# Another order for the instructions of four engines: the body of the layer loop spread over four sequences instead of two

### What is the reference?

```
for i in range(DEPTH):
    x = attn_layer(shift_tokens(x), Wqkv[i], q_scale[i], k_scale[i], Wo[i]) + x
    x = ffn_layer(shift_tokens(x), ln_g[i], ln_b[i], W1[i], b1[i], W2[i], b2[i]) + x

attn_layer:  q, k, v = split(x @ Wqkv); q = l2norm(q)*qs; k = l2norm(k)*ksc; rotary(q), rotary(k)
             softmax(8 * q k^T over the own and the previous window) v, then @ Wo
ffn_layer:   xn = layernorm(x)*g + bln; a, gate = split(xn @ W1 + b1); (a * gelu(gate)) @ W2 + b2
```

### Which lines change?

The four lists are replaced by others with the same calls. Each loop has `NJ + 9` passes instead of `NJ + 1`, since the job numbers in a body are shifted further: PE's body now holds steps of jobs `n-1` (call it a), `n-2` (b), `n-3` (c) and `n-4` (d). ACT's body is the same cut later (`n-3` to `n-5`), DVE's `n-4` to `n-7`, POOL's `n-7` to `n-9`. The lists of `read_out` are rewritten for the new order; the other waits, the buffers, the SP list and every operation stay.

The diff, cut to some of the lines that the text below speaks of:

```diff
         def layers_pe(e):
             e.wait_ge(sg("idents"), 1)
-            for n in range(NJ + 1):
...
-                centre_x(e, n - 1, [("a_y", n - 1, 3), ("a_v", n, 1), ("v_gated2", n - 2), ("v_gated0", n - 2), ("a_gelu", n - 2), ("v_xnf", n - 2)], [("a_v", n, 1), ("v_fin", n - 2), ("v_gated1", n - 2), ("a_gelu", n - 2), ("v_xnf", n - 2)])
-                variance(e, n - 1)
-                turn_p(e, n, 0, [("v_sub", n, 1), ("a_o", n - 1, 3), ("a_pt", n - 1, 3)])
-                project_rows(e, n, 2, 1, [("a_turned1", n, 1), ("v_sin1", n, 1)])
-                weigh(e, n, 0, [("a_pt", n, 0), ("v_sub", n, 1), ("a_o", n - 1, 3)])
-                gates01(e, n - 1, [("v_xnf", n - 1), ("a_y", n - 1, 3), ("a_v", n, 1), ("v_gated2", n - 2), ("v_gated0", n - 2), ("a_gelu", n - 2)], [("v_xnf", n - 1), ("a_v", n, 1), ("v_fin", n - 2), ("v_gated1", n - 2), ("a_gelu", n - 2)])
+            for n in range(NJ + 9):
...
+                centre_x(e, n - 3, [("a_v", n - 2, 1), ("a_y", n - 3, 3), ("v_gated2", n - 4), ("v_gated0", n - 4), ("a_gelu", n - 4), ("v_xnf", n - 4)], [("a_v", n - 2, 1), ("v_gated1", n - 4), ("a_gelu", n - 4), ("v_fin", n - 5), ("v_xnf", n - 4)])
+                turn_qk(e, n - 2, 3, 1, [("v_sin1", n - 1, 0), ("a_turned1", n - 2, 2)])
+                turn_qk(e, n - 2, 3, 0, [("v_sin0", n - 1, 0), ("a_turned0", n - 2, 2)])
+                variance(e, n - 3)
+                scores(e, n - 2, 2, [("a_o", n - 2, 0), ("a_pt", n - 2, 0), ("v_sub", n - 2, 1)])
...
         def layers_dve(e):
-            for n in range(NJ + 1):
...
+            for n in range(NJ + 9):
...
+                maximum(e, n - 6, 3)
+                subtract(e, n - 6, 3)
+                sum_exp(e, n - 6, 2)
...
         def layers_pool(e):
-                if n % NSEQ == 6 and n // NSEQ + 1 < DEPTH:
-                    prepare(e, n // NSEQ + 1)
-                normalise(e, n - 1, 3, 0)
-                add_rope(e, n, 0, 0)
...
+                if n >= 7 and (n - 7) % NSEQ == 6 and (n - 7) // NSEQ + 1 < DEPTH:
+                    prepare(e, (n - 7) // NSEQ + 1)
+                add_rope(e, n - 8, 2, 0)
+                refine_root(e, n - 8, 2)
+                normalise_p(e, n - 9, 3)
+                normalise(e, n - 8, 2, 1)
```

More of the change, by code:

```diff
@@ L1962, in layers_pe @@
[L1962 to L1971, removed]
@@ L1986, in layers_pe @@
[L1986 to L1989, removed]
+                down(e, n - 4, [("v_xnf", n - 3), ("a_v", n - 2, 1), ("v_gated1", n - 4), ("a_gelu", n - 4), ("v_fin", n - 5)])
+                project_out(e, n - 2, 0, [("v_xnf", n - 3), ("a_v", n - 2, 1), ("a_y", n - 3, 3), ("v_gated2", n - 4), ("v_gated0", n - 4), ("a_gelu", n - 4)])
@@ new lines, in layers_pe @@
+                project_rows(e, n - 1, 2, 1, [("a_turned1", n - 1, 0), ("v_sin1", n - 1, 1)])
+                gates2(e, n - 3)
+                turn_qk(e, n - 1, 0, 0, [("v_sin0", n - 1, 1), ("a_turned0", n - 2, 3)])
+                weigh(e, n - 2, 1, [("v_sub", n - 2, 3), ("a_pt", n - 2, 1), ("a_o", n - 2, 0)])
+                project_values(e, n - 2, 2, [("a_gelu", n - 3), ("a_y", n - 2, 0), ("v_xnf", n - 3), ("a_v", n - 2, 1), ("v_gated2", n - 4), ("v_gated0", n - 4)], [("a_gelu", n - 3), ("v_fin", n - 4), ("v_xnf", n - 3), ("a_v", n - 2, 1), ("v_gated1", n - 4)])
@@ new lines, in layers_pe @@
+                project_rows(e, n - 1, 2, 0, [("a_turned0", n - 1, 0), ("v_sin0", n - 1, 1)])
+                turn_p(e, n - 2, 2, [("a_o", n - 2, 1), ("v_sub", n - 2, 3), ("a_pt", n - 2, 1)])
+                project_out(e, n - 2, 1, [("a_v", n - 2, 2), ("a_gelu", n - 3), ("a_y", n - 2, 0), ("v_xnf", n - 3), ("v_gated2", n - 4), ("v_gated0", n - 4)])
+                turn_qk(e, n - 1, 1, 1, [("v_sin1", n - 1, 2), ("a_turned1", n - 1, 0)])
+                scores(e, n - 1, 0, [("a_pt", n - 2, 2), ("a_o", n - 2, 1), ("v_sub", n - 2, 3)])
@@ L2109, in layers_act @@
             e.preload_act_table_set(LNEXP)
-            for n in range(NJ + 1):
[L2111 to L2118, removed]
+            for n in range(NJ + 9):
+                root(e, n - 4, 2)
+                square_rows(e, n - 4, 3, 1)
+                copy_v(e, n - 5, 3)
+                copy_q(e, n - 4, 1)
+                exp_scores(e, n - 4, 0)
+                copy_out(e, n - 5, 2)
+                square_rows(e, n - 4, 3, 0)
+                copy_p(e, n - 5, 3)
+                copy_v(e, n - 4, 0)
+                copy_y(e, n - 5, 2)
+                copy_k(e, n - 4, 2)
+                exp_scores(e, n - 4, 1)
+                copy_q(e, n - 4, 2)
+                copy_out(e, n - 5, 3)
+                square_rows(e, n - 3, 0, 1)
+                log_sum(e, n - 4, 3)
+                root(e, n - 4, 3)
+                square_rows(e, n - 3, 0, 0)
+                if n == 3:
                     late_square(e, 1)
@@ L2124, in layers_act @@
                     late_root(e, 2)
[L2125 to L2132, removed]
+                copy_y(e, n - 5, 3)
+                copy_p(e, n - 4, 0)
+                copy_v(e, n - 4, 1)
+                square_x(e, n - 5)
+                copy_out(e, n - 4, 0)
+                copy_k(e, n - 4, 3)
+                log_var(e, n - 5)
+                root_var(e, n - 5)
+                copy_q(e, n - 4, 3)
+                log_sum(e, n - 3, 0)
+                root(e, n - 3, 0)
+                scale_x(e, n - 5)
+                square_rows(e, n - 3, 1, 1)
+                if n == 3:
                     late_square(e, 3)
@@ L2138, in layers_act @@
                     late_root(e, 4)
[L2139 to L2140 removed]
+                exp_scores(e, n - 4, 2)
+                copy_y(e, n - 4, 0)
+                square_rows(e, n - 3, 1, 0)
+                if n == 3:
                     late_square(e, 5)
@@ L2451, in layers_pool @@
-                refine_root(e, n, 3)
-                add_rope(e, n, 3, 1)
-                normalise(e, n, 3, 1)
+                add_rope(e, n - 7, 2, 1)
+                floor_sums(e, n - 7, 2)
         block = ctx.enter_context(nc.Block())
```

268 lines of the change are left out of this document (124 added, 144 removed).

### Where does the old version spend its time?

How to read it: one execution, slowest core, us unless ns; L and a number is a source line. 1 busy time by engine, 2 the same in 40 slices (tenths; PEclk the granted TensorE clock), 3 DMA queues, 4 the chain that set the end, 5 groups by cost and what they waited for, 6 DMA issues and landing times.

```text
span 5179.6 us, 227335 instructions
## 1 busy us (share of the span) xinstructions
PE 4874.6 (94%) x99564; PEld 3458.3 (67%) x99564; DVE 3669.3 (71%) x5109; ACT 3182.4 (61%) x4833; POOL 3469.4 (67%) x3554
## 2 busy tenths in 40 slices
PE   5999999999999789999999999999999999999998
PEld 3778778777877556666666666666666666666665
DVE  3777777777777477777777777777777777677775
ACT  3767776776776456566655665666556555555554
POOL 2777777777677566666667766766676666666664
PEclk6999999999999899999999999999999999999999
DMA  1000000000000122322232222222322223231222
GB/s 48 3 4 4 7 3 4 8 4 3 8 4 15 35 52 60 81 58 65 66 86 64 59 61 75 60 63 65 86 65 57 55 58 81 66 81 51 60 61 58
DMA packets 154831, 238.86 MB, mean 46 GB/s; under 512 B 42746, under 2 KB 53368, under 8 KB 152952
## 3 DMA queue, kind: packets, MB, share of 16 engines
q1 hardware_dynamic: 153848, 224.32, 16.5%
HBM read 24.96 MB, written 4.19 MB: 6 GB/s over the span
## 4 chain that ended last, share of the span: by engine, by line
PE 76%; ACT 8%; issue 5%; POOL 5%; DVE 4%; POOLq 0%; DVEq 0%; ACTq 0%
PE banks L172 63%; PE banks L176 12%; ACT arena L1997 1%; ACT L2097 1%; POOL arena L2399 1%; ACT arena L2026 1%; DVE arena L2264 1%; DVE arena L2262 1%; DVE arena L2260 1%; DVE arena L2269 1%; ACT arena L2093 1%; POOL arena L1450 1%; ACT arena L2077 1%; ACT arena L2069 1%; ACT arena L2082 1%
## 5 line engine op out<-in xcount | busy, mean ns | idle before, releaser
L172 PE MATMUL banks<-arena 64*32 64x64 f32 (+7 forms) x92652 | 4078.0, 249 | 249.4 <-issue 44.9
L172 PEld LDWEIGHTS banks<-arena 64*64 64x64 f32 (+3 forms) x92652 | 2714.6, 132 | 1352.8 <-issue 858.6
L2369 POOL TENSOR_TENSOR arena<-arena 128x1024 f32<-128x1024 f32 x384 | 903.8, 2364 | 414.0 <-DVE arena L2199 414.0
L176 PE MATMUL banks<-arena 128*128 128x128 f32 x6528 | 907.1, 281 | 49.3 <-POOL arena L2399 21.7
L176 PEld LDWEIGHTS banks<-arena 128*128 128x128 f32 x6528 | 733.2, 143 | 276.4 <-issue 143.2
L2399 POOL TENSOR_TENSOR arena<-arena 128x1024 f32<-128x1024 f32 x384 | 725.9, 1906 | 18.3
L2190 DVE TENSOR_TENSOR arena<-banks,arena 128x1024 f32<-128x1024 f32 x384 | 464.3, 1209 | 247.4 <-ACT arena L1997 229.5
L2406 POOL TENSOR_TENSOR arena<-arena 128x1024 f32<-128x1024 f32 x192 | 368.9, 1922 | 341.7 <-DVE arena L2234 341.7
L2213 DVE TENSOR_REDUCE arena<-banks 128x16 f32<-128x1024 f32 x192 | 235.0, 1224 | 405.8 <-PE banks L172 397.0
L2199 DVE TENSOR_TENSOR arena<-banks,arena 128x512 f32<-128x512 f32 x768 | 490.2, 679 | 0.0
L1199 DVE SCALAR_TENSOR_TENSOR arena<-banks,arena 128x256 f32<-128x256 f32 x768 | 368.6, 480 | 152.0 <-ACT arena L964 119.2
(11 more groups left out here) (136 smaller groups left out, 4550.3 us busy)
## 6 DMA issues: line engine op xcount, KB each, us to landing
arena<-arena SPq DMA_DIRECT2D x1152, 128.0 KB
arena<-arena SPq DMA_DIRECT2D x672, 64.0 KB
arena<-in_Wqkv SPq DMA_DIRECT2D x6, 1536.0 KB, 6.7
arena<-in_Wo SPq DMA_DIRECT2D x6, 512.0 KB
outT<-arena SPq DMA_DIRECT2D x4, 512.0 KB, 3.3
arena<-outT SPq DMA_DIRECT2D x8, 256.0 KB, 4.5
outT<-arena SPq DMA_DIRECT2D x8, 256.0 KB, 2.3
arena<-in_W SPq DMA_DIRECT2D x6, 341.0 KB
```

The lines of the kernel that those rows point to most:

```text
L172: return e.matmul(o, lhsT, rhs, start=start, stop=stop, skip_group_check=True)
L176: return e.transpose(o, i, mat["ident"][0:n, 0:n])
L2369: e.tensor_tensor(T1, T1, T2[i], ALU.add).then_inc(sg(f"g_rope{i}"), 1)
```

### How fast was the old version?

| | |
|---|---|
| Median of three runs | 5175.83 us |
| The profiled execution, its own time | 5181.43 us |
| Its span in the profile | 5179.6 us |
| PE, weight loads, DVE, ACT, POOL busy, share of the span | 94%, 67%, 71%, 61%, 67% |

### Did it help?

Faster: a run takes 2.2% less time than it did.

The kernel after takes 5058.7 us (median of four runs, 5051.81 to 5062.41) against 5174.07 us before (four runs, 5171.18 to 5176.24). The ratio is 0.9776, with a 95% interval of 0.9759 to 0.9793: 2.2% faster, near the 5051 us forecast. The profiled execution took 5062.41 us with a span of 5060.6, which is 119.0 less than before.

A forecast was written before the change was run, and what follows sets the result against it. PE, busy 97% in a quiet stretch, was taken as the bound. Terms -101 - 14 - 10 + 0 = -125 us took the median 5175.83 to 5051 us, range 4983 to 5130.

The forecast's parts named there:

- The three old waits: PE's waits for `square_x` (L2069), `scale_x` (L2089) and `copy_k` (L2026) all covered: 47 bodies x 2.14 = 101 us gained.
- What is tight instead: New short margins of some 0.5 to 1.2 us behind `scores` and copies; no loss likeliest, half the gain at worst.
- The named margins: PE idle released by L2220, L2047 or L2054 in each body would show that short margins fail and half comes back.
- DVE would be busy 50.6 us: DVE's load at a body of 65.6 us, 77%, scaled from its old 403 us of 540; so not the bound.
- The values' copies: Ten DMAs before `weigh` b2: 9.7 us left for 7.2 and the landing; nothing, or 47 us per us late.
- The layer's change: Five changes cost 31 us, 19 by `prepare` on POOL, 12 by the load; 14 gained, between 0 and 19.
- as now: Next block's copies start 11.75 us late behind the layer's load: 2 us five times, unchanged, nothing gained.
- PE's own halts: PE waits for its own instructions late in the layers, 53 us; 10 gained, between 53 gained and 40 lost.
- The ends: Filling and draining the longer pipeline at the start and end: 0, between -20 and +20 us.
- No change: Rival, chance 0.03: banks 6 and 7 are short, waits turn up at `project_values`; 5166 to 5186 us.
- slower: Rival, chance 0.06: `weigh` b2 waits for the values' copies; at 4 us late per body 5239 us.
- Half comes back: Rival, chance 0.27: the short margins fail about half of the time; 50 + 14 = 64 us gained, 5112 us.

The follow-up runs named there:

- the addition on POOL: Kernel after with `add_attention` moved from DVE's list to POOL's, between two `normalise`: 5038.72 us, ratio 0.975 to the kernel before.
- the shifted kernels: Kernels before and after with 64 or 128 long-fulfilled waits on PE ahead of the layers' loop: before 5153.72 and 5143.25 us, after 5059.0 and 5077.52 us.
- the fastest kernel: Kernel after with `add_attention` and `add_start` moved to POOL and the layer's loads issued one block later: 5006.66 us, ratio 0.9692 to the kernel before.

### Why was the prediction right, and where it was not?

The time (5058.7 for 5051) and its direction came out, and the mechanism of the old waits was right. The sum came out closer than its terms, and that is luck: four of the terms were off by 21 to 48 us, in both directions.

- **The three old waits (-101).** All three are gone. Their worth was larger: a body without any wait is 64.95 us (the addition on POOL), so the old order cost 67.77 - 64.95 = 2.82 us a body, not 2.14. The forecast's own count of PE's work, 64.8, had left 3.0 us and named 2.14; the remaining 0.7 went too. Where it sits is not shown. It is in PE's own time, whose fall of 47.2 us also holds the 46 x (2.14 - 1.55) = 27 us by which the starts exceed the idle.
- **What is tight instead (0).** The named margins (L2220, L2047, L2054) held. The step that failed is "DVE would be busy 50.6 us": it was 439.38 x 65.7 / 540 = 53.5, because durations were carried over from a place where POOL stood still. The price was 29.4 us at L2244, which no rival named, and 9.9 at L2275, 39 us in all. They hid because the first term was too small by nearly as much: 46 x 0.68 = 31.
- **The values' copies (0).** Right: no DMA wait in a quiet body.
- **The layer's change (-14).** Right: POOL's 12.2 us went to 0.3. The load's share stayed, 8.3 us in four waits of up to 2.2, but "as now" was misread: before, PE had no wait for a DMA, and its load bodies held 14.4 us of halts.
- **PE's own halts (-10).** Mis-sized, and for a reason that did not decide. Halts fell by 43.0 - 12.3 = 31 us, half-clock time by 27 (part of it behind the boundary's waits). The forecast argued from the spacing of the `scores` and `weigh`; the shifted kernels show that the place in the instruction stream alone moves halts and half clock from 77 to 38 us in the old order, and from 19 to 35 in the new (there partly behind the loads). What makes PE halt is not shown beyond that. Its bounds (53 gained, 40 lost) were the right kind of answer.
- **The ends (0, between -20 and +20).** 25.0 - 3.8 = 21 us lost, just past the bound: the longer pipeline fills later.

So in the bodies 140.2 us were gained where 125 were forecast, and the ends took 21 of it away. *No change* and *slower* are refuted by the time. But the sign of *no change*, a wait at `project_values`, did come in six bodies of the last layer, for 9.9 us; in quiet bodies none stands there, and none for the copies. *Half comes back* was right in kind, a short wait in nearly every body, but at another place and for 29.4 us instead of 50.

### What carries over to other kernels?

When an order changes, look at what each two-input DVE instruction will stand beside on POOL and which of the two will start first, not only at how long it took where it stood. Read a wait's cost from the distance between starts: 0.69 us of idle was worth 1.02. Before a gain of 1% is credited to an order in a long unrolled program, shift PE's instruction stream by some instructions that do nothing and time both kernels again.

### What was not expected of the hardware?

- An addition of 64x512 f32 from SBUF on DVE takes 0.69 us with POOL idle and 2.2 to 2.3 us when it starts inside POOL's 1.9 us multiplications, in two forms of instruction. If it starts first it keeps its 0.69, and POOL's instruction is 0.45 us longer. On POOL it takes 1.18 us on average in the quiet stretch.
- 64 or 128 PE instructions that do no work made the kernel before 0.3 and 0.5% faster and, with 128, the kernel after 0.4% and the fastest one 0.7% slower. With 128, PE's halts without a releaser went from 43 to 24 us in the old order and from 14 to 35 in the fastest kernel; those in the old order's five load bodies stayed, 14 and 10 us.
